# Attention stage of a graph kernel: VectorE operands in PSUM, node windows of 20, and TensorE products that nobody reads

## The chip, the cores and the metric

The kernel runs on one core of a Trainium2 chip. The metric is the device time of one execution in microseconds (us). Three runs of the kernel before took 4820.14, 4831.68 and 4832.61 us; the median is 4831.68 us.

## The reference, cut to what matters

A graph has 3125 nodes with 64 features and 103125 edges, sorted by target node. Four layers run one after another. The first is the attention layer, with four heads of 16 features:

```
h = x @ W_node                                   (3125 x 64)
attn = a_src[src] + a_dst[dst] + edge_attr @ W_edge      one value per edge and head
attn = where(attn >= 0, attn, 0.2 * attn)
attn = exp(attn - max over the edges of a target node, at least 0)
out[dst] += h[src] * attn / (sum of attn over the target's edges + 1e-8)
```

Two propagation layers (products with the matrix of edge counts) and a three-layer message network follow. The change is in the attention stage; the window width in it is a constant of the whole program.

## The kernel before, in words

The edges are cut into 202 tiles of 512 (128 partitions, J = 4 edges each). As the edges are sorted by target, the targets of a tile lie in a window of W = 24 consecutive nodes that begins at the tile's first target. The spread of the inputs allows a smaller one: the targets of no tile span more than 18 nodes.

In `attention_phase` five queues work on the tiles as a pipeline. SP loads edge features and the target window's table rows. GpSimd gathers the sources' rows (`gather`, L573), four indirect DMAs to a tile, into a ring of R = 10 buffers. Each of VectorE, ScalarE and TensorE has a list of steps, written out by hand with a lag in tiles; in its turn t an engine does each step of its list for tile t minus the lag, in the order of the list. Semaphores count tiles. The lists before the change are:

- VectorE: add_counts 2 (L619), exponent 7 (L648), mask_maxima 6 (L643), attend 2 (L605, L608, L610), merge 4 (L632), take_maxima 5 (L639), reduce 3 (L623, L625), weigh 7 (L653), build 0 (L485, L595, L598), add 8 (L661). Once in ten turns it also loads the first nodes of 20 windows into registers (L91, at the loop's branch, L69), between add and add_counts.
- ScalarE: take_index 0 (L678), evacuate 3 (L697, L700), exponential 9 (L707, L709), source_rows 2 (L686, L691).
- TensorE: turn 1 (L726, L728), scatter 8 (L778), count 1 (L737), spread_maxima 6 (L770), score_edges 1 (L747, L748), window_maxima 3 (L764), spread_window 5 (L718), turn_masked 2 (L755).

VectorE's turn s, TensorE's turn s and ScalarE's turn s + 2 work side by side: all three then hold the same tiles. So VectorE reduces tile s - 3 and then weighs tile s - 7, while ScalarE evacuates tile s - 1 and takes the exponential of tile s - 7.

`build` compares each target with the window (`s_oh`) and makes four 128 x 600 f16 key rows (`s_ohkey`, 25 blocks of nodes x 24). `count` multiplies them with one-hot source rows, in two halves of 300 columns in two PSUM banks, and `add_counts` adds the result to the uint8 count matrix. `attend` adds the scores, applies the leaky function and spreads the result over the window (`s_masked`). `reduce` takes the maximum over a tile's edges of each head and node (`s_mcol`) and puts it on a diagonal (`s_mdiag`). `weigh` multiplies the gathered features by the weights.

Of the kernel before, what the change touches and what calls it, by code (L numbers as in the profile page):

```python
# [6 lines left out]
ALU = mybir.AluOpType  # L7
# [5 lines left out]
W = 24  # L13
# [492 lines left out]
def attention_phase(nc, S, G, table0, tableA, edge_attr_16):  # L506
# [4 lines left out]
    HALF = S.NB * W // 2  # L511
    with ExitStack() as ctx:
# [15 lines left out]
        score = pair(lambda q: sb(f"s_score{q}", [P, J, H], F32))  # L528
# [12 lines left out]
        ps_a = pb("ps_counts", 1024)  # L541
        ea_in, win_in, rows_in = (ring(lambda q: sem(f"s_{n}{q}")) for n in ("ea", "wi", "ri"))
        index_ok, indexing, gathering, oh_ok, key_ok, src_ok, winbd_ok, turned, evac, scored, score_ok, attn_ok, masked_ok = (
            sem("s_" + n) for n in ("index", "indexing", "gathering", "oh", "key", "src", "wbd", "turned", "evac", "scored", "score", "attn", "masked"))
# [4 lines left out]
        with nc.Block() as block:  # L549
# [28 lines left out]
            def _(dve):  # L578

                link = Chain(dve, vch)  # L580
                for a in msg[0:2]:
                    link(dve.memset(a[:, :, C0:C0 + 1], 1.0))
                link(dve.tensor_scalar(key[:, :, :], G.rel[:, :, :], G.window[:, 0:1], None, ALU.subtract))
# [8 lines left out]
                def build(t, q, i):  # L592
                    one_hot(dve, S, G, oh[q][:, :, :], t).then_inc(oh_ok, 1)
                    dve.wait_ge(win_in[q], 16 * (i + 1))
                    dve.tensor_tensor(winbd[q][:, :, :], win[q][:, :].unsqueeze(1).broadcast_to([JW, J, H]),  # L595
                                      G.blockmask[0:JW, :, :].broadcast_to([JW, J, H]), ALU.mult).then_inc(winbd_ok, 1)
                    for j in range(J):
                        ins = dve.tensor_scalar(ohkey[q][j][:, :], G.iota_key[:, :], key[:, bass.ds(t, 1), j], None, ALU.is_equal)  # L598
                    ins.then_inc(key_ok, 1)

                def attend(t, q, i):

                    dve.wait_ge(rows_in[q], 16 * J * (i + 1))
                    dve.wait_ge(scored, t + 1)
                    dve.tensor_tensor(score[q][:, :, :], ps_s[:, 0:J * H].rearrange("p (j h) -> p j h", h=H),  # L605
                                      rows[q][:, :, D:C0], ALU.add).then_inc(score_ok, 1)
                    dve.wait_ge(score_ok, t + 1)
                    dve.scalar_tensor_tensor(rows[q][:, :, D:C0], score[q][:, :, :], 0.2, score[q][:, :, :], ALU.mult, ALU.max).then_inc(attn_ok, 1)  # L608
                    dve.wait_ge(attn_ok, t + 1)
                    dve.tensor_tensor(masked[q][:, :, :, :], rows[q][:, :, D:C0].unsqueeze(3).broadcast_to([P, J, H, W]),  # L610
                                      oh[q][:, :, :].unsqueeze(2).broadcast_to([P, J, H, W]), ALU.mult).then_inc(masked_ok, 1)

                def add_counts(t, q, i):
                    window = G.adj[:, bass.ds(windows.base(), W), :]
                    dve.wait_ge(adj_ok, t) if later(t, 1) else None
                    dve.wait_ge(adj_mm, t + 1)
                    window = window.rearrange("p (k w) b -> p k (w b)", k=2)
                    counts = ps_a[:, :].rearrange("p (k c) -> p k c", k=2)[:, :, 0:HALF]
                    dve.tensor_tensor(window, window, counts, ALU.add).then_inc(adj_ok, 1)  # L619
# [14 lines left out]
                def take_maxima(t, q, i):  # L634

                    window = G.maxima[:, bass.ds(windows.base(), W)]
                    dve.wait_ge(merged, min(t + LAG, S.T) if isinstance(t, int) else t + LAG)
                    dve.sem_inc(taking, 1)
                    dve.tensor_copy(mrep[q][:, :, :], window.unsqueeze(1).broadcast_to([H, J, W])).then_inc(mrep_ok, 1)  # L639
# [6 lines left out]
                def exponent(t, q, i):  # L646
                    dve.wait_ge(spread, t + 1)
                    dve.tensor_tensor(arg[q][:, :, :], ps_e[:, 0:J * H].rearrange("p (j h) -> p j h", h=H),  # L648
                                      rows[q][:, :, D:C0], ALU.subtract).then_inc(diff_ok, 1)

                def weigh(t, q, i):
                    dve.wait_ge(exp_ok, t + 1)
                    dve.tensor_tensor(msg[q][:, :, 0:D].rearrange("p j (h d) -> p j h d", h=H),  # L653
                                      rows[q][:, :, 0:D].rearrange("p j (h d) -> p j h d", h=H),
                                      msg[q][:, :, D:C0].unsqueeze(3).broadcast_to([P, J, H, HD]), ALU.mult).then_inc(msg_ok, 1)
# [17 lines left out]
            def _(act):  # L673
# [39 lines left out]
            def _(pe):  # L713
# [1233 lines left out]
```

## Time and profile before

| | us |
|---|---|
| median of the runs | 4831.68 |
| the profiled execution | 4830.15 |
| its span, first to last instruction | 4827.9 |
| attention stage, first gather to last add | 109 to 1374 |
| of it the 808 gathers, busy and idle before | 1002.9 and 246.9 |

The profile splits time by engine. PE is TensorE, PEld its weight loads, DVE VectorE, ACT ScalarE, POOL GpSimd. "Idle before" is the time an engine stood still just before an instruction, and what is named behind it ended that time; "issue" is a wait for nothing the profile shows. PEclk is the granted share of TensorE's clock: 1.00 is 2.4 GHz and 0.50 is 1.2 GHz. The time of a page is of one execution; its own total is 1.5 us under the median. GpSimd's spans are rough, so gathers are read by their starts as well.

### The profile page before, as it was taken

The page shows a single profiled execution, that of the slowest core. Times are in us where ns is not written, and L with a number is a line of the kernel's source. Part 1 is how long each engine was busy: PE and PEld are TensorE (multiplying, and loading weights), DVE is VectorE, ACT ScalarE, POOL GpSimd, SP SyncE. Part 2 cuts the span into 40 slices and gives each one's busy share as a digit, 9 for nine tenths or more (in the row PEclk, how much of TensorE's full clock was granted, in tenths as well). Part 3 has the DMA queues.
Part 4 walks back from the last instruction along what each step waited for, and adds up shares of the span by engine and source line. Part 5 has one row for each costly group of instructions (what it writes and reads, how often), then busy time and mean ns, then how long its engine had stood idle before and what let it go on. Part 6 is the DMA issues. An engine that isn't in the chain of part 4 may idle for free. (4 is left out here: it accounts for less than half of the span.)

```text
span 4827.9 us, 110339 instructions
## 1 busy us (share of the span) xinstructions
PE 3846.1 (80%) x30908; PEld 3376.9 (70%) x30908; DVE 3139.7 (65%) x9332; ACT 1735.2 (36%) x5928; POOL 3082.8 (64%) x3020
## 2 busy tenths in 40 slices
PE   2888888888859677777777888888877888888777
PEld 1776777766749566666665887877856787777667
DVE  5777777777775577777755666656535666656365
ACT  1444444444422255455412333333322333333220
POOL 1888888888720377777763777777727777777600
PEclk9666666666659799999976999999858889888779
DMA  1111111111100123233313444444423333333200
GB/s 30 31 29 29 28 29 29 29 28 28 28 14 2 36 71 72 69 71 70 71 43 94 127 130 124 125 126 125 127 71 87 86 86 87 86 86 86 64 1 9
DMA packets 381897, 309.55 MB, mean 64 GB/s; under 512 B 197182, under 2 KB 329258, under 8 KB 381628
## 3 DMA queue, kind: packets, MB, share of 16 engines
q0 software_dynamic: 95744, 148.65, 14.6%
q1 hardware_dynamic: 282850, 157.42, 11.6%
q8 instruction: 87, 1.43, 0.1%
q14 instruction: 182, 1.49, 0.1%
q10 hardware_dynamic: 3034, 0.56, 0.1%
HBM read 258.08 MB, written 48.27 MB: 63 GB/s over the span
## 5 line engine op out<-in xcount | busy, mean ns | idle before, releaser
L573 POOL DMA_INDIRECT s_rows<-table,s_index x808 | 1002.9, 1241 | 246.9 <-issue 238.0
L737 PE MATMUL ps_counts<-s_ohkey,s_ohsrc 128*128 128x300 f16 x1616 | 385.8, 409 | 85.8 <-issue 82.7
L1055 PE MATMUL ps_p<-parts,adj 128*128 128x192 bf16 (+1 forms) x3750 | 334.8, 250 | 67.3 <-DVE parts L1133 64.5
L1055 PEld LDWEIGHTS ps_p<-parts,adj 128*128 128x128 fp8e4 x3750 | 321.9, 118 | 80.2 <-issue 40.9
L737 PEld LDWEIGHTS ps_counts<-s_ohkey,s_ohsrc 128*128 128x128 f16 x1616 | 205.8, 137 | 193.4 <-issue 87.2
L686 ACT ACTIVATE s_away<-iota_p,src_neg 128x128 f16<-128x128 f16 x808 | 257.7, 389 | 0.7
L598 DVE TENSOR_SCALAR s_ohkey<-iota_key,s_key 128x600 f16<-128x600 f16 x808 | 248.7, 369 | 0.0
L697 ACT COPY s_ohT<-ps_turned 96x128 f32<-96x128 f32 x202 | 52.7, 261 | 541.5 <-PE ps_turned L728 541.5
L778 PEld LDWEIGHTS ps_sums<-s_oh,s_msg 128*69 128x69 f32 x1616 | 194.4, 210 | 41.2 <-DVE acc L661 29.5
L619 DVE TENSOR_TENSOR adj<-adj,ps_counts 128x600 f32 x202 | 156.2, 773 | 97.8 <-issue 92.1
L778 PE MATMUL ps_sums<-s_oh,s_msg 128*69 128x24 f32 x1616 | 193.9, 267 | 16.8 <-DVE acc L661 15.8
L755 PE MATMUL ps_masked<-ident,s_masked 128*96 128x128 f32 x808 | 185.8, 373 | 0.0
L1375 POOL DMA_INDIRECT e_rows0C<-table_c,e_index0C x136 | 129.3, 951 | 81.4 <-ACT e_index3C L1496 41.5
L1375 POOL DMA_INDIRECT e_rows2B<-src_table,e_index2B x136 | 130.0, 956 | 41.5 <-issue 39.6
L1375 POOL DMA_INDIRECT e_rows3C<-table_c,e_index3C x136 | 129.7, 954 | 41.5 <-issue 39.3
L1375 POOL DMA_INDIRECT e_rows0B<-src_table,e_index0B x136 | 129.3, 950 | 41.9 <-issue 38.7
L1375 POOL DMA_INDIRECT e_rows2C<-table_c,e_index2C x136 | 129.2, 950 | 41.4 <-issue 41.1
L1375 POOL DMA_INDIRECT e_rows1C<-table_c,e_index1C x136 | 129.2, 950 | 41.4 <-issue 38.7
L1375 POOL DMA_INDIRECT e_rows3B<-src_table,e_index3B x136 | 128.7, 946 | 41.4 <-issue 40.2
L1375 POOL DMA_INDIRECT e_rows1B<-src_table,e_index1B x136 | 128.7, 946 | 41.4 <-issue 38.4
L1375 POOL DMA_INDIRECT e_rows4B<-src_table,e_index4B x132 | 125.7, 952 | 40.2 <-issue 38.1
L1375 POOL DMA_INDIRECT e_rows4C<-table_c,e_index4C x132 | 125.1, 947 | 40.2 <-issue 36.9
(965 smaller groups left out, 12952.0 us busy)
## 6 DMA issues: line engine op xcount, KB each, us to landing
s_rows<-table,s_index POOLq DMA_INDIRECT x808
adj<-turned_counts SPq DMA_DIRECT2D x32, 312.5 KB
s_ea<-in_edge_attr_dram SPq DMA_DIRECT2D x201, 32.0 KB
e_ea0B<-in_edge_attr_dram SPq DMA_DIRECT2D x34, 128.0 KB
e_ea1B<-in_edge_attr_dram SPq DMA_DIRECT2D x34, 128.0 KB
e_ea2B<-in_edge_attr_dram SPq DMA_DIRECT2D x34, 128.0 KB
features<-e_featT_0B SPq DMA_DIRECT2D x34, 128.0 KB, 1.8
features<-e_featT_1B SPq DMA_DIRECT2D x34, 128.0 KB
```

Source lines behind the costliest of these rows:

```text
L573: pool.indirect_dma_start(rows[q][:, j, :], None, table0, bass.IndirectOffsetOnAxis(ap=index[q][:, j:j + 1], axis=0)).then_inc(rows_in[q], 16)
L598: ins = dve.tensor_scalar(ohkey[q][j][:, :], G.iota_key[:, :], key[:, bass.ds(t, 1), j], None, ALU.is_equal)
L619: dve.tensor_tensor(window, window, counts, ALU.add).then_inc(adj_ok, 1)
L686: ins = act.activation(away[q][:, j, :], G.iota_p[:, :], ACT.Abs, bias=G.src_neg[:, bass.ds(t, 1), j])
L697: act.copy(ohT[q][:, :], ps_t[0:JW, 0:P]).then_inc(evac, 1)
L737: ins = pe.matmul(ps_a[:, 512 * k:512 * k + HALF], ohsrc[q][:, j, :], ohkey[q][j][:, k * HALF:(k + 1) * HALF], start=(j == 0), stop=(j == ...
L755: ins = pe.transpose(ps_m[0:H * W, j * P:(j + 1) * P], masked[q][:, j, :, :].rearrange("p h w -> p (h w)"), G.ident[:, :])
L778: ins = pe.matmul(ps_w[0:C0 + 1, 0:W], msg[q][:, j, :], oh[q][:, j, :], start=(j == 0), stop=(j == J - 1))
L1055: ins = pe.matmul(ps[n % NPS][:, 0:n_cols], weights[:, b, m * P:(m + 1) * P], parts[(k - 1) % 2][:, b, 0:n_cols], start=(b == 0), stop=(b ...
L1375: pool.indirect_dma_start(rows[q][:, j, :], None, table, bass.IndirectOffsetOnAxis(ap=index[q][:, j:j + 1], axis=0)).then_inc(rows_in[q], 16)
```

## The change

Six things change together, all but the first inside `attention_phase`:

1. W is 20 in place of 24. The number of blocks of 128 nodes stays 25, so key rows and the count matrix's window have 500 columns. They fit one PSUM bank, and `count` issues four products of 500 columns in place of eight of 300.
2. One PSUM bank becomes VectorE's own (`ps_v`). It holds a copy of the window, of the block mask and a zero, written once; and per tile a copy of the scores and of the weights. Operations that read two operands from SBUF now read one of them from this bank: L485, L595, L610, L639 (a copy that becomes a maximum with zero), L653. `attend` writes the raw score over the gathered one, copies it to PSUM, makes `s_masked` from the raw copy, and applies the leaky function after that.
3. `weigh` first copies the weights to PSUM and waits for that copy.
4. `s_mdiag` moves from VectorE to ScalarE: a new step `stack_maxima` with lag 5, between evacuate and exponential.
5. The maximum over the edges is now taken of the raw scores.
6. TensorE gets products whose result has no reader (`stay_awake`): six of 256 columns ahead of the waits in `turn`, two of 500 columns ahead of the last wait in `turn_masked`.

```diff
-W = 24
+W = 20
@@ attention_phase
-        ps_a = pb("ps_counts", 1024)
+        ps_a, ps_v = pb("ps_counts"), pb("ps_vector")
+        v_window, v_block, v_zero = ps_v[:, 0:W], ps_v[0:JW, 32:32 + J].unsqueeze(2), ps_v[0:H, 40:41]
@@ attend
-                    dve.tensor_tensor(score[q][:, :, :], ps_s[:, 0:J * H].rearrange("p (j h) -> p j h", h=H),
+                    dve.tensor_tensor(rows[q][:, :, D:C0], ps_s[:, 0:J * H].rearrange("p (j h) -> p j h", h=H),
                                       rows[q][:, :, D:C0], ALU.add).then_inc(score_ok, 1)
                     dve.wait_ge(score_ok, t + 1)
-                    dve.scalar_tensor_tensor(rows[q][:, :, D:C0], score[q][:, :, :], 0.2, score[q][:, :, :], ALU.mult, ALU.max).then_inc(attn_ok, 1)
-                    dve.wait_ge(attn_ok, t + 1)
-                    dve.tensor_tensor(masked[q][:, :, :, :], rows[q][:, :, D:C0].unsqueeze(3).broadcast_to([P, J, H, W]),
+                    dve.tensor_copy(v_score[q], rows[q][:, :, D:C0]).then_inc(raised, 1)
+                    dve.wait_ge(raised, t + 1)
+                    dve.tensor_tensor(masked[q][:, :, :, :], v_score[q].unsqueeze(3).broadcast_to([P, J, H, W]),
                                       oh[q][:, :, :].unsqueeze(2).broadcast_to([P, J, H, W]), ALU.mult).then_inc(masked_ok, 1)
+                    dve.scalar_tensor_tensor(rows[q][:, :, D:C0], v_score[q], 0.2, rows[q][:, :, D:C0], ALU.mult, ALU.max).then_inc(attn_ok, 1)
@@ reduce
+                    if later(t, 2):
+                        dve.wait_ge(mdiag_ok, t - 1)
                     dve.wait_ge(mask_turned, t + 1)
                     dve.reduce_max(mcol[q][:, :], ps_m[0:H * W, :], axis=AX.X).then_inc(mcol_ok, 1)
-                    dve.wait_ge(mcol_ok, t + 1)
-                    dve.tensor_scalar(mdiag[q][:, :], G.stack_id[0:H * W, :], mcol[q][:, 0:1], None, ALU.mult).then_inc(mdiag_ok, 1)
@@ weigh
                     dve.wait_ge(exp_ok, t + 1)
+                    dve.tensor_copy(v_weight[q], msg[q][:, :, D:C0]).then_inc(weight_ok, 1)
+                    dve.wait_ge(weight_ok, t + 1)
@@ ScalarE
+                def stack_maxima(t, q, i):
+                    if later(t, 2):
+                        act.wait_ge(maxima, t - 1)
+                    act.wait_ge(mcol_ok, t + 1)
+                    act.activation(mdiag[q][:, :], G.stack_id[0:H * W, :], ACT.Identity, scale=mcol[q][:, 0:1]).then_inc(mdiag_ok, 1)
-                pipeline(act, S.T, [(0, take_index), (3, evacuate), (9, exponential), (2, source_rows)], R)
+                pipeline(act, S.T, [(0, take_index), (3, evacuate), (5, stack_maxima), (9, exponential), (2, source_rows)], R)
@@ TensorE
+                def stay_awake(out, columns, times):
+                    for _ in range(times):
+                        pe.matmul(out, G.iota_p[:, :], G.iota_key[:, 0:columns], start=True, stop=True)
@@ turn
-                    pe.wait_ge(ea_in[q], edges_landed(S, t, i))
                     if later(t, 1):
                         pe.wait_ge(evac, 2 * t)
+                    stay_awake(ps_t[:, 2 * P:4 * P], 2 * P, 6)
+                    pe.wait_ge(ea_in[q], edges_landed(S, t, i))
@@ turn_masked
+                    stay_awake(ps_m[:, 0:S.NB * W], S.NB * W, 2)
                     pe.wait_ge(masked_ok, t + 1)
@@ count
-                        for k in (0, 1):
-                            ins = pe.matmul(ps_a[:, 512 * k:512 * k + HALF], ohsrc[q][:, j, :], ohkey[q][j][:, k * HALF:(k + 1) * HALF],
-                                            start=(j == 0), stop=(j == J - 1))
+                        ins = pe.matmul(ps_a[:, 0:S.NB * W], ohsrc[q][:, j, :], ohkey[q][j][:, :], start=(j == 0), stop=(j == J - 1))
```

## Rows read from the trace of the kernel before

**Rows 1.** The page's costliest groups: line, engine, operation, count | busy, mean ns | idle before

```profile
L573 POOL DMA_INDIRECT s_rows<-table,s_index x808 | 1002.9, 1241 | 246.9 <-issue 238.0
L598 DVE TENSOR_SCALAR s_ohkey<-iota_key,s_key 128x600 f16<-128x600 f16 x808 | 248.7, 369 | 0.0
```

**Rows 2.** Stretches of the attention stage: length, busy by engine, PEclk, DMA

```profile
735.64:741.72 6.08, 6.08 (x34) 5.12 (x34) 5.49 (x21) 2.70 (x10) 4.88 (x4) 0.50 0.19 29
746.16:749.51 3.35, 3.35 (x34) 2.90 (x32) 3.16 (x12) 2.70 (x10) 2.53 (x3) 1.00 0.20 35
275.00:1246.00 971.00, 827.47 (x4945) 682.47 (x4944) 729.23 (x2792) 426.89 (x1544) 780.97 (x624) 0.62 0.18 29
```

**Rows 3.** One VectorE turn without a wait for rows, in order of time: start, length

```profile
734.52 0.77 DVE L619 TENSOR_TENSOR adj<-adj,ps_counts 128x600 f32 x1
735.21 0.16 DVE L648 TENSOR_TENSOR s_arg<-ps_spread,s_rows 128x16 f32<-128x16 f32 x1
735.29 0.16 DVE L643 TENSOR_TENSOR s_mbd<-ps_maxima,blockmask 96x16 f32<-96x16 f32 x1
735.37 0.16 DVE L605 TENSOR_TENSOR s_score<-ps_scores,s_rows 128x16 f32<-128x16 f32 x1
735.57 0.18 DVE L608 SCALAR_TENSOR_TENSOR s_rows<-s_score 128x16 f32<-128x16 f32 x1
...
736.70 0.67 DVE L623 TENSOR_REDUCE s_mcol<-ps_masked 96x1 f32<-96x512 f32 x1
...
737.55 0.41 DVE L653 TENSOR_TENSOR s_msg<-s_rows,s_msg 128x256 f32<-128x256 f32 x1
...
738.14 1.22 DVE L598 TENSOR_SCALAR s_ohkey<-iota_key,s_key 128x600 f16<-128x600 f16 x4
...
739.37 0.77 DVE L619 TENSOR_TENSOR adj<-adj,ps_counts 128x600 f32 x1
```

**Rows 4.** Groups between 269 and 1246 us: VectorE's idle time ahead of add_counts

```profile
L619 DVE TENSOR_TENSOR adj<-adj,ps_counts 128x600 f32 x156 | 120.6, 773 | 85.4 <-issue 82.9 <-PE ps_counts L737 2.3
```

**Rows 5.** A turn that waits for rows, in order of time

```profile
702.02 2.40 POOL L573 DMA_INDIRECT s_rows<-table,s_index  x1 [0.30 <-issue]
...
702.38 1.22 DVE L598 TENSOR_SCALAR s_ohkey<-iota_key,s_key 128x600 f16<-128x600 f16 x4
...
706.06 0.17 DVE L605 TENSOR_TENSOR s_score<-ps_scores,s_rows 128x16 f32<-128x16 f32 x1 [1.51 <-DMA s_rows<-table,s_index]
```

**Rows 6.** GpSimd alone, in order of time

```profile
742.98 1.83 POOL L573 DMA_INDIRECT s_rows<-table,s_index  x1 [0.30 <-issue]
...
746.37 1.07 POOL L573 DMA_INDIRECT s_rows<-table,s_index  x1 [0.30 <-issue]
...
749.00 0.94 POOL L573 DMA_INDIRECT s_rows<-table,s_index  x1 [0.31 <-issue]
```

**Rows 7.** VectorE beside those gathers, in order of time

```profile
743.47 1.23 DVE L598 TENSOR_SCALAR s_ohkey<-iota_key,s_key 128x600 f16<-128x600 f16 x4
...
746.07 0.56 DVE L610 TENSOR_TENSOR s_masked<-s_rows,s_oh 128x384 f32<-128x384 f32 x1
...
748.46 1.22 DVE L598 TENSOR_SCALAR s_ohkey<-iota_key,s_key 128x600 f16<-128x600 f16 x4
```

**Rows 8.** ScalarE, in order of time, in the turn of rows 3

```profile
736.20 0.22 ACT L707 ACTIVATE s_arg<-s_arg 128x16 f32<-128x16 f32 x1
736.45 0.22 ACT L709 ACTIVATE s_msg<-s_arg 128x16 f32<-128x16 f32 x1
```

**Rows 9.** ScalarE groups, 1400 to 1560 us: an activation with a scale per partition

```profile
L1074 ACT ACTIVATE parts<-x,dinv 128x64 bf16<-128x64 f32 x25 | 8.5, 344 | 0.4 <-DVEq L1098 0.4
```

**Rows 10.** TensorE's count and what follows it, at the lower clock, in order of time

```profile
736.53 2.17 PE L737 MATMUL ps_counts<-s_ohkey,s_ohsrc 128*128 128x300 f16 x8
738.50 0.44 PE L770 MATMUL ps_spread<-s_mbd,s_ohT 96*128 96x16 f32 x2
```

**Rows 11.** GpSimd groups of the second edge stage, 2700 to 3560 us

```profile
L1375 POOL DMA_INDIRECT e_rows3B<-src_table,e_index3B x124 | 117.4, 947 | 37.8 <-issue 36.9 <-ACT e_index5B L1496 0.6 <-ACT e_index0B L1496 0.3
```

More of the change, by code:

```diff
@@ L510, in attention_phase @@
     R = 10
-    HALF = S.NB * W // 2
+    assert S.NB * W <= 512
     with ExitStack() as ctx:
@@ L527, in attention_phase @@
         masked = pair(lambda q: sb(f"s_masked{q}", [P, J, H, W], F32))
-        score = pair(lambda q: sb(f"s_score{q}", [P, J, H], F32))
         mcol = pair(lambda q: sb(f"s_mcol{q}", [H * W, 1], F32))
@@ L540, in attention_phase @@
         ps_t, ps_s, ps_m, ps_x, ps_e, ps_w = (pb("ps_" + n) for n in ("turned", "scores", "masked", "maxima", "spread", "sums"))
-        ps_a = pb("ps_counts", 1024)
+        ps_a, ps_v = pb("ps_counts"), pb("ps_vector")
+        v_window, v_block, v_zero = ps_v[:, 0:W], ps_v[0:JW, 32:32 + J].unsqueeze(2), ps_v[0:H, 40:41]
+        v_score = [ps_v[:, c:c + J * H].rearrange("p (j h) -> p j h", h=H) for c in (64, 96)] * (R // 2)
+        v_weight = [ps_v[:, c:c + J * H].rearrange("p (j h) -> p j h", h=H) for c in (128, 160)] * (R // 2)
         ea_in, win_in, rows_in = (ring(lambda q: sem(f"s_{n}{q}")) for n in ("ea", "wi", "ri"))
-        index_ok, indexing, gathering, oh_ok, key_ok, src_ok, winbd_ok, turned, evac, scored, score_ok, attn_ok, masked_ok = (
-            sem("s_" + n) for n in ("index", "indexing", "gathering", "oh", "key", "src", "wbd", "turned", "evac", "scored", "score", "attn", "masked"))
+        index_ok, indexing, gathering, oh_ok, key_ok, src_ok, winbd_ok, turned, evac, scored, score_ok, attn_ok, masked_ok, weight_ok, raised = (
+            sem("s_" + n) for n in ("index", "indexing", "gathering", "oh", "key", "src", "wbd", "turned", "evac", "scored", "score", "attn", "masked", "weight", "raised"))
         mask_turned, mcol_ok, mdiag_ok, maxima, merged, adj_mm, adj_ok, cleared, vch = (
@@ L582, in _ @@
                     link(dve.memset(a[:, :, C0:C0 + 1], 1.0))
+                link(dve.tensor_copy(v_window, G.window[:, :]))
+                link(dve.tensor_copy(v_block, G.blockmask[0:JW, :, :]))
+                link(dve.memset(v_zero, 0.0))
                 link(dve.tensor_scalar(key[:, :, :], G.rel[:, :, :], G.window[:, 0:1], None, ALU.subtract))
@@ L592, in build @@
                 def build(t, q, i):
-                    one_hot(dve, S, G, oh[q][:, :, :], t).then_inc(oh_ok, 1)
+                    dve.tensor_tensor(oh[q][:, :, :], G.rel[:, bass.ds(t, 1), :].rearrange("p o j -> p (o j)").unsqueeze(2).broadcast_to([P, J, W]),
+                                      v_window.unsqueeze(1).broadcast_to([P, J, W]), ALU.is_equal).then_inc(oh_ok, 1)
                     dve.wait_ge(win_in[q], 16 * (i + 1))
                     dve.tensor_tensor(winbd[q][:, :, :], win[q][:, :].unsqueeze(1).broadcast_to([JW, J, H]),
-                                      G.blockmask[0:JW, :, :].broadcast_to([JW, J, H]), ALU.mult).then_inc(winbd_ok, 1)
+                                      v_block.broadcast_to([JW, J, H]), ALU.mult).then_inc(winbd_ok, 1)
                     for j in range(J):
@@ L616, in add_counts @@
                     dve.wait_ge(adj_mm, t + 1)
-                    window = window.rearrange("p (k w) b -> p k (w b)", k=2)
-                    counts = ps_a[:, :].rearrange("p (k c) -> p k c", k=2)[:, :, 0:HALF]
-                    dve.tensor_tensor(window, window, counts, ALU.add).then_inc(adj_ok, 1)
+                    window = window.rearrange("p w b -> p (w b)")
+                    dve.tensor_tensor(window, window, ps_a[:, 0:S.NB * W], ALU.add).then_inc(adj_ok, 1)
                 def reduce(t, q, i):
+                    if later(t, 2):
+                        dve.wait_ge(mdiag_ok, t - 1)
                     dve.wait_ge(mask_turned, t + 1)
                     dve.reduce_max(mcol[q][:, :], ps_m[0:H * W, :], axis=AX.X).then_inc(mcol_ok, 1)
-                    dve.wait_ge(mcol_ok, t + 1)
-                    dve.tensor_scalar(mdiag[q][:, :], G.stack_id[0:H * W, :], mcol[q][:, 0:1], None, ALU.mult).then_inc(mdiag_ok, 1)
                 def merge(t, q, i):
@@ L638, in take_maxima @@
                     dve.sem_inc(taking, 1)
-                    dve.tensor_copy(mrep[q][:, :, :], window.unsqueeze(1).broadcast_to([H, J, W])).then_inc(mrep_ok, 1)
+                    dve.tensor_tensor(mrep[q][:, :, :], window.unsqueeze(1).broadcast_to([H, J, W]),
+                                      v_zero.unsqueeze(2).broadcast_to([H, J, W]), ALU.max).then_inc(mrep_ok, 1)
                 def mask_maxima(t, q, i):
@@ L646, in exponent @@
                 def exponent(t, q, i):
+                    dve.wait_ge(attn_ok, t + 1)
                     dve.wait_ge(spread, t + 1)
@@ L652, in weigh @@
                     dve.wait_ge(exp_ok, t + 1)
+                    dve.tensor_copy(v_weight[q], msg[q][:, :, D:C0]).then_inc(weight_ok, 1)
+                    dve.wait_ge(weight_ok, t + 1)
                     dve.tensor_tensor(msg[q][:, :, 0:D].rearrange("p j (h d) -> p j h d", h=H),
                                       rows[q][:, :, 0:D].rearrange("p j (h d) -> p j h d", h=H),
-                                      msg[q][:, :, D:C0].unsqueeze(3).broadcast_to([P, J, H, HD]), ALU.mult).then_inc(msg_ok, 1)
+                                      v_weight[q].unsqueeze(3).broadcast_to([P, J, H, HD]), ALU.mult).then_inc(msg_ok, 1)
                 def add(t, q, i):
```

## The prediction

> **What bounds the kernel now.** I read the page's costliest groups first, then the stage in stretches, then single turns in order of time. The 808 gathers are busy 1002.9 us with 246.9 us before them [rows 1], nearly all "issue", 0.30 to a gather: GpSimd never waits for work. Together 1249.8 us, or 6.19 us for each of 202 tiles. An undisturbed gather takes 0.94, so four cost 4 x 1.25 = 4.99 us [rows 6]; the other 1.2 us are stretched gathers. VectorE waits for gathered rows, 1.51 us in such a turn [rows 5]. Where rows are there already its own turn takes 739.37 - 734.52 = 4.85 us [rows 3]. Every tenth turn it stands still ahead of add_counts, 85.4 us over 156 tiles or 0.55 a tile [rows 4]. So VectorE could go at 5.40, GpSimd goes at 6.19. TensorE needs 6.08 us a turn at 1.2 GHz (6.08 busy of 6.08) and 3.35 at 2.4 GHz; the stage's mean share is 0.62, which is 2.4 GHz for 24% of it [rows 2]. Three engines lie close together, GpSimd ahead.
>
> What stretches a gather: with the four key operations at 702.38 to 703.60 it ended at 704.42, 0.82 after them [rows 5]; at 743.47 to 744.70 it ended at 744.81, 0.11 after them [rows 6, 7]. I read two points at which a gather needs something VectorE holds: one 0.12 after its start (0.82 then remains) and one 0.82 after it (0.12 remains). L610, two SBUF inputs and no key operation, held the gather of 746.37: it took 1.07, ending 0.81 after L610's end at 746.63 [rows 6, 7]. In 748.46 to 749.68 the keys stretched nothing [rows 6, 7], so the lock isn't sure.
>
> **The change, part by part, one turn of VectorE.**
> *Shorter operands.* L619 shows (0.77 - 0.16)/584 = 1.04 ns per f32 element against a 16-element operation [rows 3]. 600 to 500 saves 0.10; `s_masked` 384 to 320 saves 0.06; `s_oh` 96 to 80 saves 0.02. Keys start 0.285 apart ((1.22 - 0.37)/3) [rows 1, 3]. Of 0.37, 0.16 is what any small operation takes and 0.21 goes with 600 elements: 100 fewer save 0.03, four times 0.12 (bounds 0 and 0.19, in proportion to 0.285). Together -0.30.
> *attend.* Three dependent operations stay three (add, copy, mask); the leaky one goes behind and costs the 0.08 between starts of small operations (735.29 to 735.37) [rows 3]: +0.09. Copies into PSUM are not in the trace; I take 0.16 as for other small ones; bounds 0.08 and 0.28.
> *PSUM operands.* L648 with one and L608 without both take 0.16 to 0.18 [rows 3]: 0, bounds -0.1 and +0.2 for five of them.
> *mdiag on ScalarE, and this is the term that decides.* ScalarE's list is in order: for VectorE's turn s it does stack_maxima(s - 3), then exponential(s - 7). The first waits for VectorE's reduce(s - 3); VectorE's very next step, weigh(s - 7), waits for the second. Before, that exponential was long done. Now after each reduce VectorE idles through mdiag, Relu and Exp. mdiag: 0.34 for 64 columns with a scale per partition [rows 9], 0.22 for 16 without [rows 8]; I take 0.31, of which 0.09 overlaps the next one. Relu to Exp is 0.25 from start to start, Exp 0.22 [rows 8]. With 0.03 for each crossing: 0.03 + 0.22 + 0.25 + 0.22 + 0.03 = 0.75, then the copy of the weights and its wait, 0.20, so weigh's product starts 0.95 after the reduce ends. Before, 737.55 - 737.37 = 0.18 [rows 3]. +0.77; bounds 0.2 (all but the copy hidden) and 1.1. Queued behind it on VectorE: build, so TensorE's turn and the keys, and add. ScalarE's 2.70 us a turn [rows 2] leave it room.
> VectorE's turn: 4.85 - 0.30 + 0.09 + 0.77 = 5.41, with the tenth-turn stop 5.41 + 0.55 = 5.96.
>
> *GpSimd.* A gather's end to the score is 706.06 - 704.42 = 1.64; the score to the keys is 738.14 - 735.37 = 2.77 now [rows 3, 5] and 2.77 + 0.77 + 0.09 - 0.08 = 3.55 after. A tile's next four gathers start 0.30, 1.55, 2.80, 4.04 after that end, the fifth at 5.29; keys would start at 5.19, 0.10 ahead of it, and last 1.10. They end 0.99 into that gather, which ends 0.82 later: 1.81, a stretch of 0.87. 4.99 + 0.87 = 5.86 a tile, under 5.96. Bounds: stretch 0 and 1.23. So GpSimd's saving (0.33) is real, but what is late next is VectorE, 0.10 above it.
>
> [...]
>
> *TensorE.* The count runs at 1.97/2400 = 0.82 ns a column at 1.2 GHz [rows 10]. 2000 columns in place of 2400: -0.33. 6 x 256 columns: +1.26. 2 x 500: +0.82. A turn is 6.08 + 1.75 = 7.83 at 1.2 GHz, and at 2.4 GHz with half of each, 3.35 + 0.88 = 4.23. Within VectorE's 5.96 it needs the upper clock for (7.83 - 5.96)/3.60 = 52% of the time. Before, it was busy for 6.08 us on end and stayed at 1.2 GHz [rows 2]; now long runs of wide f16 products are added exactly where it was waiting. I take 75%, mean turn 5.13, with +0.08 a tile for turns that fall to 1.2 GHz and make VectorE wait. Bounds 0 and the second rival.
> [...]
>
> *Elsewhere.* W = 20 shortens operations of the edge stages by 4 to 17 ns. GpSimd's gathers there follow one another (947 ns, 0.30 between, mostly "issue") [rows 11] and hide it: 0, at most 3 us.
>
> **Sum.** 5.96 + 0.08 = 6.04 a tile against 6.19: -0.15 x 202 = -30 us. From the profiled 4830.15 that is 4800; the median stands 1.5 above it: 4802.
>
> **Rivals.**
> A, larger gain: VectorE doesn't pay ScalarE's chain, because the steps slide. VectorE's turn is then 4.85, 5.40 with the stop; keys at 1.64 + 2.78 = 4.42, 0.38 into the fourth gather, held at its late point only: stretch 0.66, 5.65 a tile, -0.54 x 202 = -109, so 4722. For it: GpSimd is the bound and loses its first hold. Against it: the order of the two lists, in which nothing can slide. 11%.
> B, no difference: waits of VectorE for GpSimd and for ScalarE add instead of covering each other, +0.12 to 0.2 a tile, 6.16 to 6.24: 4825 to 4841. For it: the two bounds are 0.10 apart and the stretch is irregular. Against it: ten buffers of slack. 23%.
> C, slower: the added products don't lift the clock and TensorE becomes the bound in the attention stage. At the present 24%, 7.83 - 0.24 x 3.60 = 6.97 a tile, +0.78 x 202 = +158, so 4990. It decides once the share at 2.4 GHz is under 44% (7.83 - 3.60w over 6.25). For it: rows 2's busy turn at 0.50, and a new wait for mdiag in the middle of TensorE's turn. Against it: the added columns are 1.3 times those of the count. 9%. With it a milder form of the deciding term: 1.1 in place of 0.77 makes 6.37, 4868. 7%.
>
> **How the numbers follow.** A difference under 0.3% (14.5 us) can't be told from none here. The forecast (5.85 to 6.1, 4763 to 4815) has 50%. Faster is 50 + 11 = 61%, same 23%, slower 16%. The range reaches down past the forecast's own to near rival A, and up to the milder slow case: 4735 to 4865.
>
> **What would show it.** The new L-line of mdiag on ScalarE between reduce and Relu, and VectorE idle 0.7 before the copy of the weights, released by Exp, in every turn; VectorE's turn without rows to wait for at 5.4; VectorE's idle before the score smaller than now; gathers with a mean of 1.15 us in place of 1.241; PEclk of the stage above 0.8. Wrong if the wait before weigh is absent, if PEclk stays near 0.62, or if gathers stay at 1.24.

## The result, and the profile after

| | before | after |
|---|---|---|
| median of four runs | 4827.34 us | 4750.98 us |
| their range | 4820.14 to 4832.61 | 4745.56 to 4757.18 |
| ratio | | 0.9843, 95% interval 0.9821 to 0.9865 |

The changed kernel is 76 us faster, 1.6%. The forecast was 4802: the sign is right and the time lies in the outer range, but it lies below the forecast's own interval (4763 to 4815), and the gain is two and a half times what the sum gave. The edge stages didn't move: from first to last gather their three parts last 870, 933 and 932 us where they lasted 870, 933 and 933. The attention stage, from its first one-hot to its last add, went from 1258.7 to 1177.9 us.

First the page of the changed kernel: granted clock, a DMA queue (packets, MB, share) and groups as in [rows 1].

```profile
PEclk9898899999878899999967989898858888888779
...
q14 instruction: 97, 0.79, 0.1%
...
L575 POOL DMA_INDIRECT s_rows<-table,s_index x808 | 790.1, 978 | 361.6 <-issue 292.8
...
L604 DVE TENSOR_SCALAR s_ohkey<-iota_key,s_key 128x500 f16<-128x500 f16 x808 | 228.9, 344 | 0.0
...
L716 ACT ACTIVATE s_mdiag<-stack_id,s_mcol 80x20 f32<-80x20 f32 x202 | 62.8, 311 | 424.0 <-DVE s_mcol L631 424.0
...
L625 DVE TENSOR_TENSOR adj<-adj,ps_counts 128x500 f32 x202 | 134.5, 666 | 54.6 <-issue 52.5
```

The gathers answer to [rows 1]. Busy fell from 1002.9 to 790.1 us, and the idle time before them grew from 246.9 to 361.6. 246.9 is 0.306 for each gather, what lies between two of them even when nothing is waited for; the 115 us above it are waits. So GpSimd is no longer the bound. In every kernel below this idle time tells in one number who sets the pace: at 247 it is GpSimd.

The waits of the stage between 269 and 1246 us: who waited for whom, us in total, times, longest.

```profile
POOL s_rows L575 <- issue: 258.4, 656, 1.5
DVE ps_vector L661 <- ACT s_msg L725: 121.4, 152, 0.8
...
POOL s_rows L575 <- ACT s_index L688: 63.0, 24, 5.5
...
DVE adj L625 <- issue: 46.6, 17, 4.4
```

The second line is VectorE behind ScalarE's list: 0.80 us in nearly every turn. The wait of the score for gathered rows, 1.51 us in [rows 5], has left the list. The last line is the stop of every tenth turn, 85.4 us in [rows 4] and 46.6 here. The same stretch as in [rows 2], with the same columns:

```profile
275.00:1246.00 971.00, 819.88 (x6033) 629.09 (x6030) 745.74 (x3185) 502.56 (x1841) 651.14 (x676) 0.91 0.15 30
```

TensorE's mean granted clock is 0.91. The trace records 1.00 and 0.50 alone: 1.00 for 82% of this stretch, where it was 24%. Over the whole kernel the starts of the count's 500-column products lie 210 ns apart at 1.00 and 415 at 0.50 (medians), 2.38 and 1.20 columns a ns. These are the 2.4 and 1.2 GHz of the forecast and the expectations.

One turn in order of time (start, length, engine, what ended the idle time):

```profile
702.97 0.67 DVE L631 TENSOR_REDUCE s_mcol<-ps_masked 80x1 f32<-80x512 f32 x1
...
703.74 0.31 ACT L716 ACTIVATE s_mdiag<-stack_id,s_mcol 80x20 f32<-80x20 f32 x1 [1.95 <-DVE s_mcol L631]
703.96 0.20 ACT L723 ACTIVATE s_arg<-s_arg 128x16 f32<-128x16 f32 x1
...
704.18 0.22 ACT L725 ACTIVATE s_msg<-s_arg 128x16 f32<-128x16 f32 x1
...
704.44 0.18 DVE L661 COPY ps_vector<-s_msg 128x16 f32<-128x16 f32 x1 [0.80 <-ACT s_msg L725]
...
704.65 0.42 DVE L663 TENSOR_TENSOR s_msg<-s_rows,ps_vector 128x256 f32<-128x256 f32 x1
...
705.22 1.12 DVE L604 TENSOR_SCALAR s_ohkey<-iota_key,s_key 128x500 f16<-128x500 f16 x4
...
705.60 1.04 POOL L575 DMA_INDIRECT s_rows<-table,s_index  x1 [0.30 <-issue]
```

Read the middle four: reduce ends at 703.64, mdiag, Relu and Exp follow on ScalarE, and only then does VectorE copy the weights. The product starts 1.01 us after the reduce (0.95 was forecast). The last line is a gather beside the keys: it took 1.04, where one took 2.40 in [rows 5]. The two stand differently, though: this one began 0.38 after the keys, that one 0.36 before them.

What the forecast lacked is seen in the DMA queues between 300 and 1200 us, and in the two lengths of the stop, VectorE's rows at add_counts. The kernel before:

```profile
q14 instruction: 71, 0.58, 0.2%
```

```profile
607.87 0.78 DVE L619 TENSOR_TENSOR adj<-adj,ps_counts 128x600 f32 x1 [6.86 <-issue]
663.38 0.78 DVE L619 TENSOR_TENSOR adj<-adj,ps_counts 128x600 f32 x1 [3.60 <-issue]
```

The changed kernel, whose queue list for this stretch has no line of q14:

```profile
336.25 0.68 DVE L625 TENSOR_TENSOR adj<-adj,ps_counts 128x500 f32 x1 [4.42 <-issue]
624.77 0.68 DVE L625 TENSOR_TENSOR adj<-adj,ps_counts 128x500 f32 x1 [1.26 <-issue]
```

The profile names q14 "instruction". Before, 71 packets of 8192 bytes came in this stretch of the loop, about five for each of 14 stops; the stops lasted 3.5 to 3.7 or 6.6 to 6.9 us. After, none came and the 15 stops last 1.3 or 4.4. Before, VectorE's branch of the loop (L69) starts at 347.44 us and takes 0.07, and the engine's next instruction starts at 350.24; after, it starts at 331.04 and takes 0.06, and the next at 331.31. Over the stretch the time between the two fell from 2.74 to 0.20 us (medians; 2.69 to 2.95 and 0.20 to 0.21). Before, one packet of q14 started in each of the 14 gaps, 0.92 to 1.17 us behind the branch. "Fetch" stands below for such packets and the gap that comes with them; the trace doesn't name the engine that a packet is for. VectorE's loop has 344 traced instructions to ten tiles after the change and 314 before, so it is not the shorter loop that is fetched less.

### The profile page after: what moved, and what is told of

Read it like the earlier page. It is cut to its first block and busy times, and to the rows that moved or that the text cites. A ratio compares the mean times of both kernels' runs of the same rounds, so it can differ in the third digit from the quotient of the medians.

```text
span 4744.0 us, 112637 instructions
## 1 busy us (share of the span) xinstructions
PE 3790.1 (80%) x31716; PEld 3277.2 (69%) x31716; DVE 3080.0 (65%) x9537; ACT 1784.3 (38%) x6130; POOL 2869.5 (60%) x3020
## 5 line engine op out<-in xcount | busy, mean ns | idle before, releaser
L575 POOL DMA_INDIRECT s_rows<-table,s_index x808 | 790.1, 978 | 361.6 <-issue 292.8
L758 PE MATMUL ps_counts<-s_ohkey,s_ohsrc 128*128 128x500 f16 x808 | 217.0, 393 | 50.4 <-issue 49.9
L604 DVE TENSOR_SCALAR s_ohkey<-iota_key,s_key 128x500 f16<-128x500 f16 x808 | 228.9, 344 | 0.0
L740 PE MATMUL ps_turned<-iota_key,iota_p 128*128 128x256 f16 x1212 | 195.1, 305 | 37.5 <-PEq L134 37.5
L716 ACT ACTIVATE s_mdiag<-stack_id,s_mcol 80x20 f32<-80x20 f32 x202 | 62.8, 311 | 424.0 <-DVE s_mcol L631 424.0
L740 PEld LDWEIGHTS ps_turned<-iota_key,iota_p 128*128 128x128 f16 x1212 | 132.6, 110 | 61.5 <-issue 37.6
L625 DVE TENSOR_TENSOR adj<-adj,ps_counts 128x500 f32 x202 | 134.5, 666 | 54.6 <-issue 52.5
L799 PEld LDWEIGHTS ps_sums<-s_oh,s_msg 128*69 128x69 f32 x1616 | 135.6, 156 | 34.6 <-DVE acc L671 27.1
L799 PE MATMUL ps_sums<-s_oh,s_msg 128*69 128x20 f32 x1616 | 143.6, 225 | 4.2 <-DVE acc L671 1.3
```

Source lines behind the costliest of these rows:

```text
L575: pool.indirect_dma_start(rows[q][:, j, :], None, table0, bass.IndirectOffsetOnAxis(ap=index[q][:, j:j + 1], axis=0)).then_inc(rows_in[q], 16)
L625: dve.tensor_tensor(window, window, ps_a[:, 0:S.NB * W], ALU.add).then_inc(adj_ok, 1)
L716: act.activation(mdiag[q][:, :], G.stack_id[0:H * W, :], ACT.Identity, scale=mcol[q][:, 0:1]).then_inc(mdiag_ok, 1)
L740: pe.matmul(out, G.iota_p[:, :], G.iota_key[:, 0:columns], start=True, stop=True)
L758: ins = pe.matmul(ps_a[:, 0:S.NB * W], ohsrc[q][:, j, :], ohkey[q][j][:, :], start=(j == 0), stop=(j == J - 1))
L799: ins = pe.matmul(ps_w[0:C0 + 1, 0:W], msg[q][:, j, :], oh[q][:, j, :], start=(j == 0), stop=(j == J - 1))
```

## The experiments

Three theories stood. **Chain**: VectorE sets the pace and loses 0.8 us a turn behind ScalarE's order of steps. **Fetch**: the unforeseen part of the gain is the instruction fetch at the loop's branch, which depends on where the code lies. **Clock or ports**: that part is TensorE's faster clock, or the PSUM operands that leave the gathers alone. Ratios are to the kernel before on the same chip, with their 95% intervals. The kernels ran on different chips, on which the kernel before had medians from 4822 to 4842 us, so a difference of two medians can be some 10 us off, and the ratios are the safer comparison.

| kernel | median us | ratio | gathers busy, idle before | stops |
|---|---|---|---|---|
| exp_first | 4614.16 | 0.9551 (0.9532 to 0.9570) | 788.2, 246.9 | 46.7 |
| no_awake | 4754.04 | 0.9842 (0.9823 to 0.9861) | 787.6, 363.8 | 46.6 |
| sbuf_operands | 4780.94 | 0.9898 (0.9879 to 0.9917) | 861.6, 314.7 | 46.4 |
| before_w20 | 4807.32 | 0.9956 (0.9941 to 0.9971) | 981.2, 246.9 | 85.1 |
| before_pad64 | 4857.98 | 1.0053 (1.0033 to 1.0072) | 1027.5, 246.9 | 41.3 |
| after_pad64 | 4808.7 | 0.9941 (0.9919 to 0.9964) | 786.0, 416.0 | 87.5 |
| exp_first_no_awake | 4636.16 | 0.9593 (0.9569 to 0.9618) | 780.9, 257.4 | 46.9 |
| before_awake | 4819.71 | 0.9969 (0.9954 to 0.9983) | 989.0, 246.8 | 82.8 |
| exp_first_sbuf | 4690.98 | 0.9733 (0.9713 to 0.9753) | 862.7, 247.0 | 49.1 |
| exp_first_mdiag_vector | 4727.03 | 0.9802 (0.9784 to 0.9821) | 773.1, 353.7 | 111.5 |
| exp_first_mdiag_vector_pad | 4719.33 | 0.9754 (0.9730 to 0.9778) | 774.4, 337.9 | 94.3 |

The last column is VectorE's idle time ahead of add_counts with nothing named, 269 to 1246 us. The kernel before has 82.9 there, the changed one 46.6.

**exp_first.** The changed kernel with two steps of ScalarE's list swapped, so that the exponential no longer stands behind the step that waits for the reduce:

```diff
-pipeline(act, S.T, [(0, take_index), (3, evacuate), (5, stack_maxima), (9, exponential), (2, source_rows)], R)
+pipeline(act, S.T, [(0, take_index), (3, evacuate), (9, exponential), (5, stack_maxima), (2, source_rows)], R)
```

> The changed kernel with ScalarE's exponential ahead of stack_maxima in its turn; nothing else differs. Theory (VectorE sets the pace and idles 0.80 us a turn ahead of the copy of the weights, for the chain mdiag, Relu, Exp): that wait goes, VectorE's turn falls from 5.48 to about 4.7, and GpSimd (4.99 plus what the keys hold it) or VectorE sets 5.0 to 5.5 a tile, so 4670 to 4720 us. Rival (the wait in front of the weights only fills time in which VectorE would wait for rows anyway): 4745 to 4757 us, the idle time reappears ahead of the score.

4614.16 us: 137 less than the changed kernel, 4.5% less than the kernel before, the fastest of all. That is 56 us below the expected range: the wait went as expected, and the gathers were held for less than was thought (a mean of 0.975 us). Its turn, in order of time:

```profile
702.19 0.22 ACT L723 ACTIVATE s_arg<-s_arg 128x16 f32<-128x16 f32 x1
702.44 0.22 ACT L725 ACTIVATE s_msg<-s_arg 128x16 f32<-128x16 f32 x1
703.09 0.67 DVE L631 TENSOR_REDUCE s_mcol<-ps_masked 80x1 f32<-80x512 f32 x1
...
703.69 0.15 DVE L661 COPY ps_vector<-s_msg 128x16 f32<-128x16 f32 x1
703.85 0.31 ACT L716 ACTIVATE s_mdiag<-stack_id,s_mcol 80x20 f32<-80x20 f32 x1 [1.20 <-DVE s_mcol L631]
```

The exponential is done before the reduce starts, and the copy starts as the reduce ends. VectorE's median turn, from one reduce to the next, went from 5.49 to 4.74 us. The chain is shown. The gathers' idle time is 246.9 again: GpSimd sets the pace, at (788.2 + 246.9)/202 = 5.12 us a tile, and can't go far below the 4.99 of four undisturbed gathers.

**no_awake** and **exp_first_no_awake.** The changed kernel and exp_first, each without the products that nobody reads:

```diff
-                    stay_awake(ps_t[:, 2 * P:4 * P], 2 * P, 6)
-                    stay_awake(ps_m[:, 0:S.NB * W], S.NB * W, 2)
```

> The changed kernel without both sets of products that nobody reads. If the upper clock is what lets TensorE keep up (5.75 us a turn at 1.2 GHz even without them, and more with its wait for mdiag in the middle): PEclk of the stage falls from 0.91 to 0.6 or 0.7, turns of 5.48 become 5.8 to 6.4, 4790 to 4870 us. Rival (VectorE has slack to hide a slow TensorE): PEclk falls and the time stays within 0.3% of 4751.

> The kernel with the exponential first, without the products that nobody reads. With VectorE's turn at 4.6 to 4.75 us TensorE at 1.2 GHz (about 5.4 us a turn) should now set the pace: PEclk 0.55 to 0.7, turns of 5.4, 4650 to 4720 us. Rival (they are worth nothing here either): 4614 us within 0.3%.

no_awake went as its rival said, not as the theory. exp_first_no_awake lies between the two: more than the rival's 0.3%, less than the theory's 4650. The stretch from 275 to 1200 us, first of no_awake:

```profile
275.00:1200.00 925.00, 871.58 (x4464) 668.72 (x4465) 709.86 (x3031) 474.91 (x1750) 618.04 (x641) 0.55 0.19 30
```

and of exp_first_no_awake, with the wait of VectorE that is new in it:

```profile
275.00:1200.00 925.00, 845.83 (x4887) 664.77 (x4886) 792.01 (x3302) 507.20 (x1885) 654.05 (x681) 0.63 0.20 33
...
DVE s_mbd L650 <- PE ps_maxima L734: 22.9, 36, 0.8
```

In the changed kernel the clock falls from 0.91 to 0.55 without these products and the time stays: 4754 against 4751, with intervals one within the other. So the products, and the clock that comes with them, gave nothing of the 76 us. Once VectorE's chain is gone, TensorE at the lower clock is late now and then: 22 us (4636 against 4614; 20 by the ratios), and the wait for TensorE's maxima is 22.9 us. The products are worth about that there.

**before_awake.** The kernel before, with products like these at the same two places.

```diff
+                    stay_awake(ps_t[:, 2 * P:4 * P], 2 * P, 6)
                     pe.wait_ge(ea_in[q], edges_landed(S, t, i))
...
+                    stay_awake(ps_m[:, 0:500], 500, 2)
                     pe.wait_ge(masked_ok, t + 1)
```

> The kernel before with the products that nobody reads and nothing else. Theory: GpSimd sets its pace, the upper clock only shortens the few turns in which TensorE was busy throughout (6.03 us), 4815 to 4830 us, PEclk of the stage 0.85 or more. Rival (TensorE's work of 7.8 us a turn at 1.2 GHz gets in the way): over 4845 us. Rival (the clock was the main limit): under 4790 us.

0.3% faster, 15 us, as expected; the granted clock of the stage is 0.84. The gathers' busy time fell by 14 (1002.9 to 989.0), and the idle time before them stayed. TensorE isn't the bound there, GpSimd is; that the products shift when VectorE's keys meet a gather would explain it, but no run shows it.

**sbuf_operands** and **exp_first_sbuf.** The changed kernel and exp_first, with VectorE's own bank replaced by a tile in SBUF. All instructions stay; only what they read is elsewhere.

```diff
-        ps_a, ps_v = pb("ps_counts"), pb("ps_vector")
+        ps_a, ps_v = pb("ps_counts"), sb("s_vector", [P, 256], F32)
```

> The changed kernel with VectorE's own PSUM bank replaced by an SBUF tile: same instructions, same order, but the operations have two SBUF inputs again. If operations with two SBUF inputs hold gathers: the mean gather goes from 0.978 us towards 1.2, GpSimd needs 5.9 to 6.2 a tile and sets the pace, 4770 to 4830 us. [...]

> The kernel with the exponential first, and VectorE's own PSUM bank replaced by an SBUF tile. There VectorE's turn is 4.6 to 4.75 us and no longer hides held gathers. Theory (two SBUF inputs ahead of the keys are what makes the keys hold a gather at its early point): 0.5 to 1.4 us a tile of held gathers, GpSimd at 5.5 to 6.4 a tile, 4690 to 4830 us. Rival (the lower hold seen behind the changed kernel came with other phases only): mean gather near 0.98 and 4614 us within 0.5%.

The group of the gathers in sbuf_operands:

```profile
L575 POOL DMA_INDIRECT s_rows<-table,s_index x808 | 861.6, 1066 | 314.7 <-issue 238.9
```

and in exp_first_sbuf:

```profile
L575 POOL DMA_INDIRECT s_rows<-table,s_index x808 | 862.7, 1068 | 247.0 <-issue 223.4
```

In both a gather takes 0.09 us more, 72 to 75 us over 808. The held time is 4 x 0.124 = 0.50 us a tile, the lower edge of what was expected. With exp_first GpSimd has no waits to put that into, sets the pace (247.0), and 77 us show (4691 against 4614; 88 by the ratios). In the changed kernel it had waits (361.6 to 314.7 of idle time), and 30 us show (4781 against 4751; 27 by the ratios). GpSimd doesn't set the pace there, against the expectation. These 30 are not the gathers' alone, for the edit also turns two copies into PSUM into copies from SBUF to SBUF. The group of the first, in the changed kernel and in sbuf_operands, from 269 to 1246 us:

```profile
L614 DVE COPY ps_vector<-s_rows 128x16 f32<-128x16 f32 x169 | 30.0, 177 | 5.8
L614 DVE COPY s_vector<-s_rows 128x16 f32<-128x16 f32 x165 | 40.9, 248 | 5.7
```

All 202 took 0.18 us before the swap. After it 77 took 0.23 to 0.43, and 67 of them ended just as a gather did, 0.94 after its start: here the gather holds VectorE. VectorE's median turn is 5.57 in sbuf_operands in place of 5.49. Over 202 tiles that is 17 us by estimate, over half of the 30.

Where a gather is held is seen when two with the same place beside the keys are set side by side. First exp_first, then exp_first_sbuf:

```profile
713.23 0.42 DVE L663 TENSOR_TENSOR s_msg<-s_rows,ps_vector 128x256 f32<-128x256 f32 x1
713.49 0.94 POOL L575 DMA_INDIRECT s_rows<-table,s_index  x1 [0.30 <-issue]
713.79 1.26 DVE L604 TENSOR_SCALAR s_ohkey<-iota_key,s_key 128x500 f16<-128x500 f16 x4
...
706.16 0.42 DVE L663 TENSOR_TENSOR s_msg<-s_rows,s_vector 128x256 f32<-128x256 f32 x1
706.43 1.55 POOL L575 DMA_INDIRECT s_rows<-table,s_index  x1 [0.30 <-issue]
706.74 1.12 DVE L604 TENSOR_SCALAR s_ohkey<-iota_key,s_key 128x500 f16<-128x500 f16 x4
```

Both gathers begin about 0.26 us into the product and 0.3 ahead of the keys. With the weights in PSUM the gather takes 0.94 and the keys 0.14 us more than their 1.12; with them in SBUF the gather waits until 0.12 after the last key. Of all gathers beside the keys with the product running 0.12 us after their start, 2 of 76 took over 1.2 us in exp_first and 131 of 131 in exp_first_sbuf. Away from the keys, with `s_masked` being made at that moment, none of 47 took over 0.97 us in the one and 52 of 67 in the other. No gather with a copy at that moment did either, so it is operations with two inputs in SBUF that make this difference. Nearer to the keys PSUM doesn't help: all 20 gathers that began about 0.2 ahead of them took over 1.3 us, in exp_first as in the changed kernel.

The mean mixes two cases. Of the 808 gathers, 183 took over 1.2 us in the kernel before, 30 in the changed one, 139 in sbuf_operands. In the changed kernel the keys run beside gathers too, but mostly don't hold them. The pair above shows this for gathers that start during the product. It doesn't explain those that start 0.4 us after the first key: in sbuf_operands 46 of 74 took over 1.2 us, in the changed kernel none of 102. Why they do is open.

**before_w20.** The kernel before with the window width alone.

```diff
-W = 24
+W = 20
```

> The kernel before with windows of 20 nodes alone. Theory (the keys' time is on GpSimd's path, 1.22 to 1.10 us a tile): 0.12 us a tile or 24 us less, 4800 to 4812 us. Rival (the narrower window changes neither bound): 4827 within 0.3%.

4807.32, 0.44% or 21 us faster, as expected. The gathers' busy time fell by 22 us and the idle time stayed, which fits shorter keys that hold a gather for less.

**before_pad64** and **after_pad64.** Both kernels with 64 increments of a semaphore that nobody reads, once, ahead of VectorE's loop. They only move the code behind them, by estimate by half of a packet of q14: in the kernel before, from 1446.1 to 1587.1 us, 13 packets of the other instruction queue, q8, came with 16384 bytes each for 1669 matmuls and 1667 weight loads, which makes 64 bytes an instruction and 4096 for 64 of them.

```diff
+                pads = sem("s_pads")
+                for _ in range(64):
+                    dve.sem_inc(pads, 1)
                 link = Chain(dve, vch)
```

> The kernel before with 64 semaphore increments (about 4 us in all) put ahead of VectorE's attention loop, so that the loop's code lies elsewhere. Theory (the 2.7 us between the loop's branch and the next instruction, once in ten turns, is the code being fetched again, and depends on where the code lies): the gap falls to 0.2 us and the instruction packets of the stage (71 between 300 and 1200 us) vanish; as GpSimd sets the pace, at most part of the 2.5 us a ten turns comes back, 4800 to 4832 us. Rival (the gap belongs to the body's size or to what it does): gap and packets stay, 4831 us with the padding's 4.

> The changed kernel with the same 64 increments. Theory: moved by half of the 8192-byte packets that instructions come in, the loop no longer lies as it did, the gap after its branch is 2.7 us again, and as VectorE sets the pace all of it counts: 2.5 us x 19 = 48 us more, 4795 to 4805 us. Rival (layout is not the cause): gap stays 0.2 us, 4751 to 4757 us.

The two kernels change places. VectorE's rows at add_counts in before_pad64, whose queue list between 300 and 1200 us has no line of q14:

```profile
612.44 0.78 DVE L622 TENSOR_TENSOR adj<-adj,ps_counts 128x600 f32 x1 [4.15 <-issue]
672.72 0.78 DVE L622 TENSOR_TENSOR adj<-adj,ps_counts 128x600 f32 x1 [1.00 <-issue]
```

and in after_pad64, with that line:

```profile
341.12 0.68 DVE L628 TENSOR_TENSOR adj<-adj,ps_counts 128x500 f32 x1 [6.96 <-issue]
644.99 0.68 DVE L628 TENSOR_TENSOR adj<-adj,ps_counts 128x500 f32 x1 [4.02 <-issue]
```

```profile
q14 instruction: 75, 0.61, 0.2%
```

Between 300 and 1200 us the gap behind the loop's branch is 0.23 us (median) in before_pad64, with no packet, and 2.83 in after_pad64, with 75. The fetch goes with the place of the code, not with what the change does. With it the changed kernel takes 4808.7 us (4 above the expected range), which is 0.98% of the kernel before, or 47 us, more than without it. VectorE's stops grew by 41 in the stretch of the table; the page's group, over all 202 tiles, has 98.1 us of idle time in place of 54.6, so 43. The increments themselves take the rest: the first one-hot starts 6.5 us later with them. That is about the part of the gain which the forecast lacked (76 against 30).

The other half surprised me: without its fetch the kernel before is not faster, as was expected, but 0.5% slower (26 us). Its group of gathers:

```profile
L573 POOL DMA_INDIRECT s_rows<-table,s_index x808 | 1027.5, 1272 | 246.9 <-issue 242.5
...
DVE s_score L608 <- DMA s_rows<-table,s_index: 164.5, 122, 1.6
```

The gathers' busy time grew by 25 us, which is the whole difference. GpSimd sets the pace there, and while VectorE stands still its gathers run unheld: the longest of the 68 that began in a stop of the kernel before took 0.95. A shorter stop takes that from it, and VectorE spends what it saved waiting for rows (the second line; 106.6 before). In before_pad64 29 gathers began during a stop, and none of them took over 0.96 us. An estimate from this is 39 x (1.27 - 0.94) = 13 of the 25 us; the rest is not accounted for. The same 2.7 us cost nothing in one kernel and 41 to 43 us in the other.

**exp_first_mdiag_vector** and **exp_first_mdiag_vector_pad.** exp_first with mdiag back on VectorE, right behind the reduce; the second has the 64 increments too.

```diff
                     dve.reduce_max(mcol[q][:, :], ps_m[0:H * W, :], axis=AX.X).then_inc(mcol_ok, 1)
+                    dve.wait_ge(mcol_ok, t + 1)
+                    dve.tensor_scalar(mdiag[q][:, :], G.stack_id[0:H * W, :], mcol[q][:, 0:1], None, ALU.mult).then_inc(mdiag_ok, 1)
@@
-pipeline(act, S.T, [(0, take_index), (3, evacuate), (9, exponential), (5, stack_maxima), (2, source_rows)], R)
+pipeline(act, S.T, [(0, take_index), (3, evacuate), (9, exponential), (2, source_rows)], R)
```

> The kernel with the exponential first and mdiag back on VectorE, in its old place. Theory: VectorE pays about 0.15 us a turn, a hand-over of 0.03 us and ScalarE's 0.31 us leave TensorE's wait, VectorE's turn 4.75 to 4.9 and the wait is no more: 4614 plus 0 to 30 us. Rival (mdiag, an operation with SBUF in and out, holds gathers): mean gather 1.05 or more, over 4645 us.

> The kernel with the exponential first and mdiag on VectorE, with 64 semaphore increments ahead of VectorE's attention loop. Without them its loop's branch was followed by 3.6 us without an instruction, 81 instruction packets came between 300 and 1200 us, and it took 4727 us. Theory (code fetched again, not mdiag, made that kernel 113 us slower than the one with mdiag on ScalarE): gap 0.2 us, packets near 0, and 4727 - 19 x 3.4 = 4662 us or a little less, plus the padding's 4. Rival (mdiag on VectorE costs it all): 4720 us or more.

Both theories missed. The rival of the first had the time (over 4645 us) but not the reason: the mean gather is 0.957 us, not 1.05, so no hold by mdiag shows. VectorE's rows at add_counts, without the increments:

```profile
612.24 0.68 DVE L625 TENSOR_TENSOR adj<-adj,ps_counts 128x500 f32 x1 [4.85 <-issue]
670.83 0.68 DVE L625 TENSOR_TENSOR adj<-adj,ps_counts 128x500 f32 x1 [7.98 <-issue]
```

and with them:

```profile
606.54 0.68 DVE L628 TENSOR_TENSOR adj<-adj,ps_counts 128x500 f32 x1 [4.02 <-issue]
664.41 0.68 DVE L628 TENSOR_TENSOR adj<-adj,ps_counts 128x500 f32 x1 [7.11 <-issue]
```

This loop lies badly again (81 packets of q14 between 300 and 1200 us and a gap of 3.53 us, the median), and 64 increments don't cure it (81 again, and 2.97 us). Against exp_first the first is 113 us slower (121 by the ratios): its stops are 65 us longer, and the median turn is 5.00 us in place of 4.74, 0.26 x 180 = 47 us for some 180 turns in the loop. For the second it is 2.0% or 98 us, 48 of it stops. Counted so, some 50 us are left for mdiag on VectorE, and the rest is the fetch. That is a sum and not a measurement: no kernel with mdiag on VectorE and a short stop was run.

## Why the prediction was right or wrong

**The bound.** Right. GpSimd paced the kernel before: in before_w20, before_awake and before_pad64 the gathers' busy time changed by -22, -14 and +25 us and the whole by -21, -15 and +26, with the idle time before them at 246.9.

**Shorter operands.** Right. add_counts 0.67 (forecast 0.67), keys 1.12 (1.10), masked 0.49 (0.50), small copies into PSUM 0.18 (0.16).

**mdiag on ScalarE, the deciding term.** Right in its mechanism and nearly in its size: mdiag 0.311 us (0.31), the product 1.01 behind the reduce (0.95), VectorE's turn 5.49 (5.41). The 0.03 for each crossing had no row behind it: from VectorE to ScalarE it took 0.10 (703.64 to 703.74), back 0.04. exp_first shows that it was the order of two steps, not the step. Rival A (4722) assumed that the steps slide; they didn't.

**The tenth-turn stop. This step failed.** The prediction wrote "with the tenth-turn stop 5.41 + 0.55 = 5.96": it carried [rows 4] over as if it were a property of the loads. It held two things, the loads into registers (L91; a stop of 1.3 or 4.4 us without a fetch) and the 2.7 us behind the branch in which packets of q14 come. The second went when the code moved. The stop is 46.6/169 = 0.28 a tile: -0.27, or 55 us over 202 tiles in the prediction's way of counting. Over all 202 tiles the page's groups have 97.8 us of idle time ahead of add_counts before and 54.6 after, so 43 us in fact. I had seen "issue" ahead of add_counts and not asked the queues what arrived in it; the instruction queue's packets stood on the page. And since this term sat in VectorE's turn, it began to count as soon as VectorE became the bound, as after_pad64 shows: with the fetch back, 4808.7 stands 7 from the forecast 4802, and 6.5 of it is the increments.

**GpSimd.** Wrong in size, without weight. A stretch of 0.87 us a tile was forecast, so a mean gather of 1.15; the gathers take 0.978 and the stretch is 4 x (0.978 - 0.944) = 0.14. I took the keys to hold a gather whatever stood ahead of them. The pair under exp_first_sbuf shows that for a gather that starts 0.3 ahead of the keys the operation before them decides. The two points of the prediction, 0.12 and 0.82 us into a gather, are borne out: in the kernel before, the changed one and exp_first all 250 gathers beside the keys that took over 1.2 us end 0.12 or 0.82 after the last key. GpSimd has 115 us of waits in the changed kernel, so this moved nothing there; it is what lets exp_first go as low as 4614.

**PSUM operands.** For VectorE's operations with two inputs, nothing, as forecast (the product takes 0.42 either way). Against copies within SBUF they save VectorE 0.08 us a turn. In all they are worth about 30 us here, and 77 in exp_first, where it is the gathers' time. The prediction had the direction for the gathers, from one of 1.07.

**TensorE.** The granted clock was 1.00 for 82% of the time (75% forecast), and rival C (4990) fell with it. What the added products would cost at the lower clock, C's reason, no run shows. I had given TensorE 7.83 us a turn at 1.2 GHz with them; without them it needs fewer, and leaving the clock low and the products out is no loss in this kernel (no_awake). That the products raise the clock, and to 1.00 for 75% of the time, was an assumption of the forecast, with no row behind it. The runs show the rise: a granted clock of 0.91 with the products and 0.55 without them, and in the kernel before 0.84 with them (before_awake) and 0.62 without. The +0.08 a tile for slow turns was nearly nothing: at the lower clock no_awake took 3 us more, 0.015 a tile.

**The sum.** 6.04 a tile was forecast; 6.19 less 76/202 is 5.81. With +0.08 for VectorE's turn, -0.27 for the stop and the 0.08 for slow turns left out, the sum makes 5.77. The last 0.04 is not placed.

**Rival B** (no difference) had waits add up between two bounds 0.10 apart. They proved to be 5.77 for VectorE and (790.1 + 246.9)/202 = 5.13 for GpSimd, so it had no ground.

**Elsewhere.** Right: the edge stages kept their times.

## What to carry to other kernels

An idle time that nothing explains is not a constant: ask what it is made of, the DMA queues of instructions included, before carrying it over to a kernel whose code lies elsewhere. When a step moves to another engine's in-order list, its place in that list matters more than its length: here 0.31 us of work cost 0.8 us a turn, and swapping two entries gave 137 us, the best kernel of this study. What a saving is worth depends on who sets the pace; the idle time ahead of the busiest engine's instructions, against its smallest value, says who that is.

## What the runs showed of the hardware

- Between the branch of VectorE's loop and the engine's next instruction lay 2.74 us in the kernel before (314 traced instructions to a turn of the loop) and 0.20 us in the changed one (344), in the median; between 300 and 1200 us 71 packets of 8192 bytes came on q14, "instruction", in the first and none in the second. 64 semaphore increments ahead of the loop made it 0.23 us and no packet in before_pad64, 2.83 us and 75 packets in after_pad64. exp_first_mdiag_vector has 3.53 us and 81 packets, and with the increments 2.97 us and 81. What makes a place a good one is open.
- Without packets on q14, the stop with the loads into registers alternates between 1.3 and 4.4 us in the changed kernel, and between 1.0 and 4.2 in before_pad64; the load itself (L91) takes 1.35 or 4.50 us in both. The cause is open.
- Key comparisons beside a gather can more than double its time (2.40 for 0.94) in one kernel and mostly leave it alone in another whose neighbouring operations read PSUM: 183 of 808 gathers over 1.2 us in the kernel before, 30 in the changed one. For a gather with the product running 0.12 us after its start, the product's inputs decide: with both in SBUF 131 of 131 took over 1.2 us (exp_first_sbuf), with one in PSUM 2 of 76 (exp_first).
- The hold works both ways: a copy of 128x16 f32 from SBUF to SBUF took 0.18 us, or up to 0.43, ending as a gather ended (sbuf_operands); the same copy into PSUM took 0.18 in all of 202 cases (the changed kernel).
